# Window attention: k projected and normed ahead of q, and its scaling moved from VectorE to GpSimd

## The chip, the cores and the metric

The program runs on one core of one Trainium2 chip. The time is device time in microseconds (us) for one execution of the whole program, from start to end; smaller is better. The kernel before has a median of 3028.08 us over 3 runs (3024.53 to 3029.25).

## The reference

A network of four blocks on 4096 tokens of 256 features, float32: a long convolution, a mixture of eight experts, attention within chunks of 64 tokens, and two layers of window attention with a gated feed-forward part. Only the window attention is touched. For each of its two layers (x is [4096, 256], 8 heads of 64):

```
h = shift_token(x)
q, k, v = split(h @ wqkv)            # each [4096, 8 heads, 64]
q = q / |q| * q_scale ; k = k / |k| * k_scale      # norm per token and head
q, k = rotary(q, k)                  # turn by position, with a growing/shrinking scale
sim = 8 * q k^T  over the token's window of 128 and the window before it, masked
o = softmax(sim) v
x = x + o @ wo
```

## The kernel before

The kernel writes its engines' programs out by hand: for each stage there is one function per engine (`sync`, `gpsimd`, `scalar`, `vector`, `tensor`), and each runs its own list in order. Semaphores counted per tile (`Count`, `wait`, lines 25 to 45) join them. `tile_pairs` (line 134) runs a body over pairs of tiles: the first and last pair written out, those between in a loop of the engine. A tile is a window of 128 tokens; there are 32 per layer, 64 in all.

The rotation commutes with the division by the norm, so q and k are turned first and divided later. Of tile t+1, all of this is done while tile t is still in its softmax:

- TensorE projects q, k and v (`project`, line 565, a=0 for q and a=1 for k; `project_v`). ScalarE squares q and k out of PSUM (`square`, line 359).
- VectorE turns q or k (`rotate`, line 439: a product with the cosines on line 447, one with the sines on line 450, their sum on line 460), sums the squares of q and k in one instruction and holds them over a floor (`norms`, lines 467 and 471).
- GpSimd raises the sums to the power -1/2, for k and then for q (line 338). Behind this it scales the next tile's rotary table (line 331).
- VectorE multiplies the turned k by its inverse norm (`normalise_k`, line 477). The inverse norm of q is used only later: in the softmax's bias (line 500) and as the scale of the exponential (line 384).
- TensorE transposes q (`turn_q`, line 591) and the scaled k (`turn_k`, line 599); ScalarE and VectorE copy them to SBUF (lines 369 and 484).

Of tile t itself TensorE makes the scores in two halves (`scores`, line 612), VectorE adds the mask and takes the row's top (line 494), ScalarE makes the exponentials (line 384), TensorE transposes the probabilities, four heads' pairs in turn (`pT_pair`, line 627), and multiplies them by v (`values`, line 640). The softmax's totals are inverted (line 506), transposed (`turn_inv`, line 649), copied by ScalarE (line 396), written to DRAM and read back spread over the partitions by SyncE's queue (`spread`, lines 286 and 290), and multiplied into the output of tile t in the middle of tile t+1 (`scale_o`, line 512). Then follow the output projection (line 654) and the residual (line 518).

The lists around the change, of one tile t:

- VectorE: mask pairs 0 and 1, `scale_o`(t-1), mask pairs 2 and 3, turn q, norms of both, residual(t-1), invert totals, turn k, scale k, copy of k's transposes.
- TensorE: scores half 0, project q, scores half 1, transposes of pair 0, project k, pair 1, output projection(t-1), transpose q, pair 2, transpose inverse totals, pair 3, project v, transpose k, values, transposes of x(t+2).
- SyncE: reload x for t+2, store y(t-1), load the residual's x, then write the inverse totals and read them back twice, once per half of the partitions.

Of the kernel before, what the change touches and what calls it, by code (L numbers as in the profile page):

```python
# [15 lines left out]
P = 128  # L16
# [151 lines left out]
def window_attention(s, banks, ident, w_qkv, w_o, weights_in, rotary, mask_dram, inv_rows):  # L168
# [43 lines left out]
    def at_layer(layer, s, before, x_in, x_out, qk_scale, prefetch):  # L212
# [10 lines left out]
        rot_ready, squared, normed2 = c("rot_ready"), c("squared", 2), c("normed2")  # L223
        norm_floor, norm_inv = c("norm_floor"), c("norm_inv", 2)
# [5 lines left out]
        y_ps, y_done = c("y_ps"), c("y_done")  # L230

# [13 lines left out]
        def sync(sp):  # L245
# [52 lines left out]
            spread(0, 0, 0)  # L298
            with sp.Fori(0, TILES // 2 - 2) as i:
                step(i * 2 + 1, 1)  # L300
                spread(i * 2 + 1, 1, i)
                step(i * 2 + 2, 0)
                spread(i * 2 + 2, 0, i + 1)
            step(TILES - 3, 1)
            spread(TILES - 3, 1, TILES // 2 - 2)
# [3 lines left out]
            spread(TILES - 2, 0, TILES // 2 - 1)  # L309
            store(TILES - 2, 0)  # L310
            spread(TILES - 1, 1, TILES // 2 - 1)
# [4 lines left out]
        def gpsimd(pool):  # L316
            for q in (rot_ready, norm_inv):
                q.prime(pool)
# [9 lines left out]
            def tile(t, u, i):  # L328
# [21 lines left out]
        def scalar(act):  # L350
# [8 lines left out]
            def square(t, a):  # L359

                wait(act, normed2, t - 1)
                wait(act, qk_ps, t, a + 1)
# [37 lines left out]
            for a in (0, 1):  # L400
                square(0, a)
# [2506 lines left out]
```

## Time and profile before

| | |
|---|---|
| median of 3 runs | 3028.08 us |
| the profiled execution's own time | 3028.55 us |
| its span, first to last instruction | 3026.7 us |
| TensorE busy | 2655.9 us (88%) |
| VectorE busy | 1570.7 us (52%) |
| ScalarE busy | 1142.5 us (38%) |
| GpSimd busy | 568.3 us (19%) |
| mean granted TensorE clock | 0.949 |

The window attention is two stretches, from 1443 to 1975 us and from 2233 to 2772 us after the span's start. Times in rows of the timeline are microseconds from the span's start; L12 is line 12 of the kernel before. A row of the timeline may merge several equal instructions (x4); its first number is the first one's start, its second their time together. PE is TensorE, DVE VectorE, ACT ScalarE, POOL GpSimd, SPq SyncE's queue of DMA commands.

### The profile page before, as it was taken

The numbers are of one execution on the slowest core, as the hardware profiler recorded it, in microseconds if no ns is written. First come the engines' busy times: TensorE is split into PE (matmuls) and PEld (weight loads), VectorE is DVE, ScalarE is ACT, GpSimd is POOL, SyncE is SP. The second block draws the span as 40 slices with busy tenths as digits, with TensorE's granted clock in tenths as the row PEclk, the third lists the DMA queues.
The fourth block names the chain that finished last, engine by engine and source line by source line (L and its number), as shares of the span: only waits on it lengthen the run. The fifth ranks groups of instructions, "written<-read, shape, count | busy, mean of one in ns | idle before, by whom it ended". The sixth has DMA issues, their size and how long they took to land. (4 is left out here: it accounts for less than half of the span.)

```text
span 3026.7 us, 60870 instructions
## 1 busy us (share of the span) xinstructions
PE 2655.9 (88%) x20086; PEld 1929.4 (64%) x20087; DVE 1570.7 (52%) x4355; ACT 1142.5 (38%) x2676; POOL 568.3 (19%) x545
## 2 busy tenths in 40 slices
PE   3886786799999956999899999899989999998998
PEld 1456676699999954887455555555645555555555
DVE  4765453411111135999577777633337777774443
ACT  1660022022222213665456556521125655663111
POOL 0000020122222210111222222211112222222121
PEclk9998985699999987999899999999989999999999
DMA  2007735255555553222211111211121111111211
GB/s 60 28 14 240 210 119 171 84 185 178 181 181 178 186 181 132 69 69 83 67 55 49 55 57 49 68 53 53 35 68 54 50 55 57 49 53 58 66 56 38
DMA packets 237089, 279.58 MB, mean 92 GB/s; under 512 B 21850, under 2 KB 211123, under 8 KB 236854
## 3 DMA queue, kind: packets, MB, share of 16 engines
q1 hardware_dynamic: 213164, 240.35, 25.2%
q10 hardware_dynamic: 16906, 18.88, 2.1%
q0 software_dynamic: 6912, 18.88, 2.0%
q8 instruction: 72, 1.18, 0.2%
q14 instruction: 35, 0.29, 0.0%
HBM read 237.37 MB, written 40.67 MB: 92 GB/s over the span
## 5 line engine op out<-in xcount | busy, mean ns | idle before, releaser
L338 POOL TENSOR_TENSOR win_inv_norm<-win_norm,win_minus_half 128x8 f32<-128x8 f32 x128 | 228.7, 1805 | 745.9 <-DVE win_norm L471 745.9
L384 ACT ACTIVATE win_probs<-win_masked,win_bias,win_inv_norm 128x256 f32<-128x256 f32 x512 | 303.2, 595 | 101.7 <-DVE win_bias L500 101.7
L1061 PE MATMUL last_ps<-ffn_hT,last_w_up 128*128 128x512 f32 (+1 forms) x704 | 304.8, 592 | 0.1
L2584 PEld LDWEIGHTS expert_ps_h<-expert_xT,first_high 128*128 128x128 f32 x2304 | 270.5, 193 | 5.5 <-issue 1.9
L2584 PE MATMUL expert_ps_h<-expert_xT,first_high 128*128 128x128 f32 x2304 | 271.0, 276 | 1.3 <-DVE expert_xT L2548 0.7
L2603 PE MATMUL expert_ps_y<-first_low,expert_hT 128*128 x1152 | 260.4, 379 | 0.0
L494 DVE CUSTOM_DVE_ANT_0 win_masked<-last_ps,win_mask 128x256 f32<-128x256 f32 x512 | 196.2, 420 | 120.5 <-issue 99.1
L572 PE MATMUL last_ps<-last_w_qkv,win_hT 128*128 128x512 f32 x512 | 253.3, 619 | 1.2 <-issue 0.7
L1061 PEld LDWEIGHTS last_ps<-ffn_hT,last_w_up 128*128 128x128 f32 (+1 forms) x704 | 132.5, 188 | 162.8 <-issue 162.0
L2603 PEld LDWEIGHTS expert_ps_y<-first_low,expert_hT 128*128 128x128 f32 x1152 | 213.3, 190 | 26.1
L2536 ACT ACTIVATE expert_hT<-expert_ps_h 128x512 f32<-128x512 f32 x144 | 86.1, 598 | 283.4 <-PE expert_ps_h L2584 283.4
L1045 PE MATMUL last_ps<-last_w_down,ffn_hidden 128*128 128x256 f32 x768 | 174.4, 381 | 5.5 <-DVE ffn_hidden L993 5.5
L1045 PEld LDWEIGHTS last_ps<-last_w_down,ffn_hidden 128*128 128x128 f32 x768 | 143.7, 190 | 36.6 <-DVE ffn_hidden L993 11.1
L2548 DVE COPY expert_xT<-expert_ps_x 128x256 f32<-128x256 f32 x72 | 30.6, 425 | 255.2 <-PE expert_ps_x L2573 255.2
L921 ACT ACTIVATE ffn_act_g<-last_ps,ffn_bias_up 128x512 f32<-128x512 f32 x80 | 55.0, 687 | 281.8 <-PE last_ps L1061 281.8
L627 PE MATMUL last_ps<-last_ident,win_probs 128*128 128x128 f32 x1024 | 160.4, 280 | 0.0
L993 DVE SCALAR_TENSOR_TENSOR ffn_hidden<-last_ps,ffn_bias_up,ffn_act_g 128x512 f32<-128x512 f32 x96 | 71.8, 748 | 169.6 <-ACT ffn_act_g L921 169.6
L612 PE MATMUL last_ps<-win_kT,win_qT 64*128 64x256 f32 x1024 | 147.1, 406 | 10.9 <-DVE win_top L494 10.5
L391 ACT COPY win_pT<-last_ps 128x512 f32<-128x512 f32 x256 | 148.3, 579 | 21.6 <-PE last_ps L627 21.5
L627 PEld LDWEIGHTS last_ps<-last_ident,win_probs 128*128 128x128 f32 x1024 | 116.6, 142 | 59.4 <-issue 48.8
L572 PEld LDWEIGHTS last_ps<-last_w_qkv,win_hT 128*128 128x128 f32 x512 | 89.6, 195 | 88.4 <-issue 88.4
L2559 DVE COPY expert_y<-expert_ps_y 128x256 f32<-128x256 f32 x72 | 30.6, 425 | 217.8 <-PE expert_ps_y L2603 217.8
(264 smaller groups left out, 4718.0 us busy)
## 6 DMA issues: line engine op xcount, KB each, us to landing
first_high<-expert_up SPq DMA_DIRECT2D x72, 1024.0 KB, 5.1
first_low<-taps_by_start SPq DMA_DIRECT2D x32, 576.0 KB, 5.7
first_low<-taps_by_start ACTq DMA_DIRECT2D x32, 576.0 KB, 5.3
win_inv_wide<-inv_rows SPq DMA_DIRECT2D x128, 128.0 KB, 2.9
first_low<-expert_down SPq DMA_DIRECT2D x8, 1024.0 KB
first_low<-out_rows SPq DMA_DIRECT2D x16, 512.0 KB, 8.8
win_rot<-rotary SPq DMA_DIRECT2D x64, 128.0 KB, 2.2
inner<-win_y SPq DMA_DIRECT2D x64, 128.0 KB, 1.7
```

Of the source, the lines that this page charges most:

```text
L338: pool.tensor_tensor(inv_norm[u][:, a, :], norm2[:, a, :], minus_half[:, :], ALU.pow)\
L384: act.activation(probs[:, p % 2, j, :], masked[:, p % 2, j, :], ACT.Exp, bias=bias[:, p, j:j + 1], scale=inv_norm[u][:, 0, h:h + 1], accum ...
L391: act.copy(pT[:, p, :, :], ps_T[:, p % 2, :, :]).then_inc(pT_sb.sem, 1)
L494: dve.tensor_tensor_reduce(out=masked[:, p % 2, j, :], in0=ps_s[:, j, p % 2, :], in1=mask[:, which, :, :].rearrange("p a k -> p (a k)"), s ...
L572: mm = pe.matmul(ps_qk[:, a, :], hT[u][:, k, :], w_qkv[:, k, a * INNER:(a + 1) * INNER], start=(k == 0), stop=(k == KT - 1))
L612: mm = pe.matmul(ps_s[:, j, p % 2, :], qT[half, p, :], kT[half, p, :, :].rearrange("d a k -> d (a k)"), start=True, stop=True)
L627: mm = pe.transpose(ps_T[:, p % 2, n, :], probs[:, p % 2, n // 2, (n % 2) * P:(n % 2 + 1) * P], ident[:, :])
L1045: mm = pe.matmul(ps_y[b][:, (n % 2) * DIM:(n % 2 + 1) * DIM], hidden[:, f, n * P:(n + 1) * P], w_down[:, f, :], start=(f == 0), stop=(f == ...
L1061: mm = pe.matmul(bank[0:m, f % 2, :], w_up[:, k, cols:cols + m], hT[:, k, :], start=(k == 0), stop=(k == KT - 1))
L2536: act.activation(hT[u][:, 4 * n:4 * n + 4, :], ps_h[:, u, n, :].rearrange("p (f t) -> p f t", f=4), ACT.Gelu)\
L2584: mm = pe.matmul(ps_h[:, u, n, f * P:(f + 1) * P], w_up[u][:, k, cols], xT[u][:, k, :], start=(k == 0), stop=(k == KT - 1))
L2603: mm = pe.matmul(ps_y[:, u, 0:DIM], hT[u][:, f, :], w_down[:, bass.ds((expert * FT + f) * DIM, DIM)], start=(f == 0), stop=(f == FT - 1))
```

## The change

On each engine k takes the place ahead of q. The norms are made one at a time. The scaling of k leaves VectorE; GpSimd does it between the power of k and the power of q. On TensorE the transposes of q and of the inverse totals go behind the projection of v. On SyncE the writing of the inverse totals goes ahead of the store and the load. The core of the diff:

```diff
+        def turn(a):
+            return 2 - a
...
-            def spread(t, u, pair):
-                wait(sp, inv_sb, t)
-                wait(sp, oT_done, t - 2)
+            def write_inverse(t, u):
+                wait(sp, oT_done, t - 2)
+                wait(sp, inv_sb, t)
                 sp.dma_start(inv_rows[u], inv_turned[u][:, :]).then_inc(inv_stored[u], DMA)
+            def spread(u, pair):
                 sp.wait_ge(inv_stored[u], (pair + 1) * DMA)
...
-            def step(t, u):
+            def step(t, u, pair):
                 reload(t, u)
+                write_inverse(t, u)
                 store(t - 1, 1 - u)
                 load_res(t + 1, 1 - u)
+                spread(u, pair)
...
-            step(TILES - 3, 1)
-            spread(TILES - 3, 1, TILES // 2 - 2)
+            step(TILES - 3, 1, TILES // 2 - 2)
+            write_inverse(TILES - 2, 0)
             store(TILES - 3, 1)
             load_res(TILES - 1, 1)
             yield
-            spread(TILES - 2, 0, TILES // 2 - 1)
+            spread(0, TILES // 2 - 1)
...
-                wait(pool, norm_floor, t)
-                wait(pool, k_done, t - 2)
-                wait(pool, exp_done, t - 2)
-                for a in (1, 0):
+                def inverse(a):
+                    wait(pool, norm_floor, t, turn(a))
                     pool.tensor_tensor(inv_norm[u][:, a, :], norm2[:, a, :], minus_half[:, :], ALU.pow)\
                         .then_inc(norm_inv.sem, 1)
+                wait(pool, exp_done, t - 2)
+                inverse(1)
+                wait(pool, norm_inv, t, 1)
+                wait(pool, turned_done, t, 1)
+                wait(pool, kT_ps, t - 1)
+                pool.tensor_tensor(k_turned[:, :, :], turned[:, 1, :, :],
+                                   inv_norm[u][:, 1, :].unsqueeze(2).to_broadcast([P, HEADS, HEAD_DIM]), ALU.mult)\
+                    .then_inc(k_done.sem, 1)
+                inverse(0)
...
                 if more:
-                    square(t + 1, 0)
+                    square(t + 1, 1)
                 pT_copy(t, 0)
                 exps(t, u, 2)
                 if more:
-                    square(t + 1, 1)
+                    square(t + 1, 0)
                 pT_copy(t, 1)
                 exps(t, u, 3)
+                pT_copy(t, 2)
+                pT_copy(t, 3)
+                turned_inv(t, u)
                 if more:
                     turned_q(t + 1)
-                pT_copy(t, 2)
-                turned_inv(t, u)
-                pT_copy(t, 3)
...
-            def norms(t):
-                wait(dve, squared, t)
-                wait(dve, norm_inv, t - 1)
-                dve.reduce_sum(norm2[:, :, :].rearrange("p a h -> p (a h)"),
-                               squares[:, :, :].rearrange("p a (h d) -> p (a h) d", h=HEADS), axis=AX_X)\
+            def norm(t, a):
+                wait(dve, squared, t, turn(a))
+                wait(dve, norm_inv, t - 1, turn(a))
+                dve.reduce_sum(norm2[:, a, :], squares[:, a, :].rearrange("p (h d) -> p h d", h=HEADS), axis=AX_X)\
                     .then_inc(normed2.sem, 1)
...
                 if more:
+                    rotate(t + 1, 1 - u, 1)
+                    norm(t + 1, 1)
                     rotate(t + 1, 1 - u, 0)
-                if more:
-                    norms(t + 1)
+                invert_total(t, u)
                 if not first(t):
                     add_residual(t - 1, 1 - u, i + u - 1)
-                invert_total(t, u)
                 if more:
-                    rotate(t + 1, 1 - u, 1)
-                    normalise_k(t + 1, 1 - u)
+                    norm(t + 1, 0)
                     turned_k(t + 1, 1 - u)
...
                 scores(t, 0)
                 if more:
-                    project(t + 1, 1 - u, 0)
+                    project(t + 1, 1 - u, 1)
                 scores(t, 1)
                 pT_pair(t, 0, more)
                 if more:
-                    project(t + 1, 1 - u, 1)
+                    project(t + 1, 1 - u, 0)
                 pT_pair(t, 1, more)
                 if not first(t):
                     project_out(t - 1)
-                if more:
-                    turn_q(t + 1)
                 pT_pair(t, 2, more)
-                turn_inv(t, u)
                 pT_pair(t, 3, more)
                 if more:
                     project_v(t + 1, 1 - u)
+                turn_inv(t, u)
+                if more:
+                    turn_q(t + 1)
                     turn_k(t + 1)
                 values(t)
```

VectorE's rows of one tile in the loop, from the last bias of the softmax to the copy of k's transposes (win_by_cos, win_by_sin and win_turned are the rotation's two products and their sum, win_norm the sums of squares). Before:

```order
L500 SCALAR_TENSOR_TENSOR win_bias<-win_top,win_inv_norm 128x2
L447 TENSOR_TENSOR win_by_cos<-last_ps,win_rot_s 128x512
L450 TENSOR_TENSOR win_by_sin<-last_ps,win_rot_s 128x512
L460 TENSOR_TENSOR win_turned<-win_by_cos,win_by_sin 128x512
L467 TENSOR_REDUCE win_norm<-win_squares 128x16
L471 TENSOR_TENSOR win_norm<-win_norm,win_floors 128x16
L518 TENSOR_TENSOR win_y<-last_ps,win_x_res 128x256
L506 RECIPROCAL win_inv_total<-win_total 128x8
L447 TENSOR_TENSOR win_by_cos<-last_ps,win_rot_s 128x512
L450 TENSOR_TENSOR win_by_sin<-last_ps,win_rot_s 128x512
L460 TENSOR_TENSOR win_turned<-win_by_cos,win_by_sin 128x512
L477 TENSOR_TENSOR win_k_turned<-win_turned,win_inv_norm 128x512
```

With the change:

```order
L508 SCALAR_TENSOR_TENSOR win_bias<-win_top,win_inv_norm 128x2
L464 TENSOR_TENSOR win_by_cos<-last_ps,win_rot_s 128x512
L467 TENSOR_TENSOR win_by_sin<-last_ps,win_rot_s 128x512
L477 TENSOR_TENSOR win_turned<-win_by_cos,win_by_sin 128x512
L484 TENSOR_REDUCE win_norm<-win_squares 128x8
L487 TENSOR_TENSOR win_norm<-win_norm,win_floors 128x8
L464 TENSOR_TENSOR win_by_cos<-last_ps,win_rot_s 128x512
L467 TENSOR_TENSOR win_by_sin<-last_ps,win_rot_s 128x512
L477 TENSOR_TENSOR win_turned<-win_by_cos,win_by_sin 128x512
L514 RECIPROCAL win_inv_total<-win_total 128x8
L526 TENSOR_TENSOR win_y<-last_ps,win_x_res 128x256
L484 TENSOR_REDUCE win_norm<-win_squares 128x8
```

The first turn and the first norm are now k's; the multiplication by the inverse norm is gone, and the reciprocal of the totals stands behind both turns.

GpSimd's rows of one tile in the loop. Before:

```order
L331 TENSOR_TENSOR win_rot_s<-win_rot,win_scales 128x256
L338 TENSOR_TENSOR win_inv_norm<-win_norm,win_minus_half 128x8 x2
```

With the change:

```order
L340 TENSOR_TENSOR win_rot_s<-win_rot,win_scales 128x256
L345 TENSOR_TENSOR win_inv_norm<-win_norm,win_minus_half 128x8
L353 TENSOR_TENSOR win_k_turned<-win_turned,win_inv_norm 128x512
L345 TENSOR_TENSOR win_inv_norm<-win_norm,win_minus_half 128x8
```

The multiplication of k, 128 x 512, now stands between the two powers.

TensorE's rows of one tile, from the output projection to the values, as written out in the first pair (win_turned is the turned q, win_probs the probabilities). Before:

```order
L654 MATMUL last_ps<-last_w_o,win_oT 128x256 x4
L591 MATMUL last_ps<-last_ident,win_turned 128x128 x4
L627 MATMUL last_ps<-last_ident,win_probs 128x128 x4
L649 MATMUL last_ps<-last_ident,win_inv_total 8x128
L627 MATMUL last_ps<-last_ident,win_probs 128x128 x4
L580 MATMUL last_ps<-last_w_qkv,win_hT 128x512 x2
L599 MATMUL last_ps<-last_ident,win_k_turned 128x128 x4
```

With the change:

```order
L659 MATMUL last_ps<-last_w_o,win_oT 128x256 x4
L632 MATMUL last_ps<-last_ident,win_probs 128x128 x8
L587 MATMUL last_ps<-last_w_qkv,win_hT 128x512 x2
L654 MATMUL last_ps<-last_ident,win_inv_total 8x128
L598 MATMUL last_ps<-last_ident,win_turned 128x128 x4
L606 MATMUL last_ps<-last_ident,win_k_turned 128x128 x4
```

The transposes of q and of the inverse totals now stand behind the projection of v, directly ahead of those of k.

## Rows read from the trace of the kernel before

**Rows 1.** Busy time in the second layer's loop: stretch, its length, engines, granted clock.
```profile
2313.00:2731.00 418.00, 388.26 (x2472) 244.13 (x2472) 299.04 (x962) 246.57 (x676) 108.43 (x78) 1.00 0.18 53
```
**Rows 2.** Timeline of TensorE, two tiles in a row, second layer: start, time, instruction.
```profile
2490.22 1.14 PE L612 MATMUL last_ps<-win_kT,win_qT 64*128 64x256 f32 x8
...
2503.21 0.65 PE L599 MATMUL last_ps<-last_ident,win_k_turned 128*128 128x128 f32 x4 [0.25 <-DVE win_k_turned L477]
...
2506.06 1.13 PE L612 MATMUL last_ps<-win_kT,win_qT 64*128 64x256 f32 x8
...
2516.60 0.27 PE L649 MATMUL last_ps<-last_ident,win_inv_total 128*8 128x128 f32 x1 [0.71 <-DVE win_inv_total L506]
...
2517.25 1.88 PE L580 MATMUL last_ps<-last_w_qkv,win_hT 128*128 128x512 f32 x4
2519.51 0.65 PE L599 MATMUL last_ps<-last_ident,win_k_turned 128*128 128x128 f32 x4 [0.37 <-DVE win_k_turned L477]
...
2522.36 0.49 PE L612 MATMUL last_ps<-win_kT,win_qT 64*128 64x256 f32 x2
```
**Rows 3.** Timeline of VectorE, the same two tiles, cut to the steps used.
```profile
2498.41 1.21 DVE L467 TENSOR_REDUCE win_norm<-win_squares 128x16 f32<-128x1024 f32 x1
...
2501.61 0.69 DVE L460 TENSOR_TENSOR win_turned<-win_by_cos,win_by_sin 128x512 f32<-128x512 f32 x1
...
2509.54 0.69 DVE L512 TENSOR_TENSOR win_oT<-last_ps,win_inv_wide 128x512 f32<-128x512 f32 x1
...
2512.32 0.16 DVE L500 SCALAR_TENSOR_TENSOR win_bias<-win_top,win_inv_norm 128x2 f32<-128x2 f32 x1
2512.60 0.69 DVE L447 TENSOR_TENSOR win_by_cos<-last_ps,win_rot_s 128x512 f32<-128x512 f32 x1
...
2513.98 0.69 DVE L460 TENSOR_TENSOR win_turned<-win_by_cos,win_by_sin 128x512 f32<-128x512 f32 x1
2514.59 1.21 DVE L467 TENSOR_REDUCE win_norm<-win_squares 128x16 f32<-128x1024 f32 x1
2515.83 0.17 DVE L471 TENSOR_TENSOR win_norm<-win_norm,win_floors 128x16 f32<-128x16 f32 x1
...
2517.90 0.70 DVE L460 TENSOR_TENSOR win_turned<-win_by_cos,win_by_sin 128x512 f32<-128x512 f32 x1 [0.21 <-issue]
2518.69 0.69 DVE L477 TENSOR_TENSOR win_k_turned<-win_turned,win_inv_norm 128x512 f32<-128x512 f32 x1
```
**Rows 4.** Timeline of GpSimd, both powers of the two tiles.
```profile
2500.08 3.72 POOL L338 TENSOR_TENSOR win_inv_norm<-win_norm,win_minus_half 128x8 f32<-128x8 f32 x2 [12.04 <-DVE win_norm L471]
...
2516.25 3.24 POOL L338 TENSOR_TENSOR win_inv_norm<-win_norm,win_minus_half 128x8 f32<-128x8 f32 x2 [11.76 <-DVE win_norm L471]
```
**Rows 5.** Groups by shape: instruction, count, busy us, mean ns of one, idle us before.
```profile
L331 POOL TENSOR_TENSOR win_rot_s<-win_rot,win_scales 128x256 f32<-128x256 f32 x64 | 46.5, 727 | 5.0 <-DMA win_scales<-qk_scale 4.9
L883 POOL TENSOR_TENSOR ffn_x<-ffn_x,ffn_x_outer 128x1024 f32<-128x1024 f32 x8 | 18.9, 2356 | 0.6
L1423 DVE TENSOR_TENSOR chunk_scores<-chunk_scores,chunk_top 128x1024 f32<-128x1024 f32 x32 | 39.2, 1225 | 1.1
```
**Rows 6.** Line 338 alone: shortest, median and longest in ns, first and last start.
```profile
L338 POOL TENSOR_TENSOR win_inv_norm<-win_norm,win_minus_half x128: 1635/1637/2125, 1451.5 to 2742.3; 128x8 f32<-128x8 f32 x128
```
**Rows 7.** Timeline of SyncE's queue, inverse totals of a tile, and around the second-last tile.
```profile
2517.56 0.30 SPq L286 DMA_DIRECT2D inv_rows<-win_inv_turned  x1
2519.39 1.26 SPq L290 DMA_DIRECT2D win_inv_wide<-inv_rows  x2
...
2741.81 0.38 SPq L803 DMA_DIRECT2D ffn_x<-inner  x1
...
2749.10 1.40 SPq L820 DMA_DIRECT2D ffn_bias_down<-b  x1
...
2753.84 1.24 SPq L290 DMA_DIRECT2D win_inv_wide<-inv_rows  x2
```
**Rows 8.** Line 290, from issue to landing.
```profile
DMA to landing us min/median/max: 2.8/2.9/4.0
```

More of the change, by code:

```diff
@@ L291, in spread @@
                                  rows.to_broadcast([HEAD_DIM, PAIRS, P])).then_inc(inv_spread[u], DMA)
-            def step(t, u):
+            def step(t, u, pair):
                 reload(t, u)
+                write_inverse(t, u)
                 store(t - 1, 1 - u)
                 load_res(t + 1, 1 - u)
-            spread(0, 0, 0)
+                spread(u, pair)
+            write_inverse(0, 0)
+            spread(0, 0)
             with sp.Fori(0, TILES // 2 - 2) as i:
[L300 to L303, printed above, removed]
-            step(TILES - 3, 1)
-            spread(TILES - 3, 1, TILES // 2 - 2)
+                step(i * 2 + 1, 1, i)
+                step(i * 2 + 2, 0, i + 1)
+            step(TILES - 3, 1, TILES // 2 - 2)
+            write_inverse(TILES - 2, 0)
             store(TILES - 3, 1)
@@ L316, in gpsimd @@
         def gpsimd(pool):
-            for q in (rot_ready, norm_inv):
+            for q in (rot_ready, norm_inv, k_done):
                 q.prime(pool)
@@ L359, in square @@
             def square(t, a):
-                wait(act, normed2, t - 1)
-                wait(act, qk_ps, t, a + 1)
+                wait(act, normed2, t - 1, turn(a))
+                wait(act, qk_ps, t, turn(a))
                 act.activation(squares[:, a, :], ps_qk[:, a, :], ACT.Square, scale=(0.125, 1.0)[a])\
@@ L399, in scalar @@
             turned_h(0, 0)
-            for a in (0, 1):
+            for a in (1, 0):
                 square(0, a)
@@ L432, in vector @@
         def vector(dve):
-            for q in (normed2, norm_floor, cos_done, sin_done, turned_done, k_done, kT_sb, s_masked, bias_done,
+            for q in (normed2, norm_floor, cos_done, sin_done, turned_done, kT_sb, s_masked, bias_done,
                       inv_done, oT_done, y_done):
@@ L439, in rotate @@
             def rotate(t, u, a):
-                wait(dve, squared, t, a + 1)
+                wait(dve, squared, t, turn(a))
                 wait(dve, rot_ready, t)
-                wait(dve, turned_done, t - 1, a + 1)
+                wait(dve, turned_done, t - 1, turn(a))
                 H2 = HEAD_DIM // 2
@@ L453, in rotate @@
                     .then_inc(sin_done.sem, 1)
-                wait(dve, cos_done, t, a + 1)
-                wait(dve, sin_done, t, a + 1)
+                wait(dve, cos_done, t, turn(a))
+                wait(dve, sin_done, t, turn(a))
                 if a == 0:
@@ L518, in add_residual @@
                 dve.tensor_tensor(y[u][:, :], ps_y, x_res[u][:, :], ALU.add).then_inc(y_done.sem, 1)
+            rotate(0, 0, 1)
+            norm(0, 1)
             rotate(0, 0, 0)
-            norms(0)
-            rotate(0, 0, 1)
-            normalise_k(0, 0)
+            norm(0, 0)
             yield
@@ L566, in project @@
                 wait(pe, hT_sb, t)
-                wait(pe, squared, t - 1, a + 1)
-                wait(pe, sin_done, t - 1, a + 1)
+                wait(pe, squared, t - 1, turn(a))
+                wait(pe, sin_done, t - 1, turn(a))
                 if a == 0:
@@ L584, in turn_q @@
             def turn_q(t):
-                wait(pe, turned_done, t, 1)
+                wait(pe, turned_done, t)
                 if first(t):
@@ L588, in turn_q @@
                 else:
-                    wait(pe, pT_sb, t - 1, 2)
+                    wait(pe, pT_sb, t - 1)
                 for n in range(PAIRS):
@@ L621, in pT_pair @@
                     wait(pe, hT_sb, t + 1 if more else t)
-                elif p == 2 or not more:
+                else:
                     wait(pe, pT_sb, t, p - 1)
-                else:
-                    wait(pe, qT_sb, t + 1)
                 for n in range(4):
@@ L647, in turn_inv @@
                 if not last(t):
-                    wait(pe, sin_done, t + 1, 1)
+                    wait(pe, sin_done, t + 1)
                 pe.transpose(ps_qk[0:HEADS, 0, 0:P], inv_total[u][:, :], ident[:, :]).then_inc(inv_ps.sem, 1)
@@ L663, in tensor @@
                 before.read(pe, 0)
-            for a in (0, 1):
+            for a in (1, 0):
                 project(0, 0, a)
```

19 lines of the change are left out of this document (7 added, 12 removed).

## The prediction

> **What bounds the kernel now.** I began with the busy times by stretch. In the loop of the second layer the granted clock is 1.00, TensorE is busy 388 of 418 us, the other engines far less [rows 1]. That looks like a kernel bound by TensorE, but its ends are modelled and overlap, so the next view is the timeline of two tiles in a row. A tile runs from one first half of scores to the next: 15.84 us (2490.22 to 2506.06), then 16.30 us (2506.06 to 2522.36), together 32.14 us, and this repeats through both layers: a short and a long tile [rows 2]. In both, TensorE stands idle ahead of the transposes of k (line 599) until VectorE has scaled k; it then takes 2.85 us from there to the next tile's scores (2503.21 to 2506.06, 2519.51 to 2522.36). So the tile's length is the moment at which the scaled k is there, plus 2.85. I read VectorE's list to see what makes that moment. After the last bias it runs without a real pause: turn q, norms of both, residual, reciprocal, turn k, scale k [rows 3]. The scaled k is done at 2518.69 + 0.69 = 2519.38, and TensorE starts 0.13 later. GpSimd's two powers run beside the turn of k and are not waited for: k's is over at 2516.25 + 1.64 = 2517.89 [rows 4, 6]. What costs time is thus the order: k's chain stands behind all of q's on VectorE.
>
> **The change, part by part (long tile).**
> The turn of k takes the place of q's, with the same shapes, so its sum is done when the norm now starts, at 2514.59 [rows 3]. The norm of k alone has 512 instead of 1024 elements. From 1024 to 512 elements another VectorE instruction goes from 1.23 to 0.69 us, a fall of 0.53 [rows 3, 5], so I take 1.21 - 0.53 = 0.68. With the pause of 0.03 and the 0.17 of the floor, k's sum of squares is ready at 2515.47 instead of 2516.00.
> The power starts 0.25 after the floor as now (2516.00 to 2516.25), at 2515.72, and ends 1.64 later at 2517.36.
> The scaling on GpSimd is an operation that the trace doesn't show at this size. From 256 to 1024 elements a GpSimd product or sum goes from 0.73 to 2.36 us [rows 5]; on the line between, 512 elements take 1.27 us. The bounds are these two rows, 0.73 and 2.36; I take 1.27, since both are plain two-input instructions of GpSimd, and one that repeats an operand has no row at this size. A GpSimd instruction that waits for the one before it starts 0.08 after it (0.6 us idle over 8 [rows 5]), so the product could start at 2517.44.
>
> Now the place where two engines meet. After k's floor VectorE turns q: 0.12 of pause (as between bias and cosines), 1.38 to the start of the sum, 0.69 for it [rows 3], so q's sum runs from 2516.97 to 2517.66. Such a sum and a GpSimd instruction get in each other's way in this trace: in the short tile the two powers take 3.72 us, in the long one 3.24, and the longest power takes 2.13 instead of 1.64 [rows 4, 6]; the pair of 3.72 ended at 2503.80, 1.50 after the sum of 2501.61 to 2502.30, as if its second power had begun to read only then [rows 3, 4]. So I let the product read from 2517.66 on; of its 1.27 about 0.14 (1.64 - 1.50) lie before the reading, and it ends at 2517.66 + 1.13 = 2518.79. TensorE follows at 2518.92, where it now starts at 2519.51: **0.59 us less**.
> In the short tile the norm starts at 2498.41 [rows 3]. The same steps give the floor at 2499.29, q's sum until 2501.48, the product's end at 2502.61 and TensorE at 2502.74 instead of 2503.21: **0.47 us less**.
> Together 1.06 us per pair. Every tile but the last of a layer prepares the next, and the first tile of each layer fills the pipe in another rhythm, so I count 60 tiles, 30 pairs: 31.8 us.
>
> What must not be late instead:
> - TensorE ahead of k's transposes. Its wait of 0.71 for the reciprocal [rows 2] no longer stands ahead of the projection of v, and the transposes of q don't either, so the projection starts ahead of today's 2517.25 by up to these 0.71 + 0.65 and, by the 0.6 that pair 3's exponentials may cost, no less than about 0.7; it is over by 2518.4. The reciprocal ends some 0.1 after q's sum, 2517.8; then 0.27 for the inverse and 0.65 for q [the time of four transposes, rows 2], at most 2518.75. That is before 2518.92, by little. If TensorE were late by that chain the gain would shrink by the difference alone.
> - The second norm (0.68), the second floor and q's power come after the product. They end near 2521; the next tile's first bias, which needs them, comes over 3 us later. VectorE's list grows by 0.68 + 0.68 - 1.21 + 0.17 and loses 0.69, so it doesn't grow.
> - SyncE. The inverse totals are transposed at 2517.8 instead of 2516.60, so 1.2 later. The write was issued at 2517.56 and read back from 2519.39 on [rows 7]. Now the write goes ahead of store and load, near 2518.6, and is read back near 2520.4; the second read, 0.6 behind it, lands 2.9 after its issue (at most 4.0 [rows 8]), at 2523.9 to 2525.0. Its reader in the next tile is at 2509.54 + 16.30 - 0.59 = 2525.25 [rows 3, 2]. Hidden, with 1.3 us to spare on the median, 0.2 on the longest.
> - At each layer's end the feed-forward part's loads occupy this queue from 2741.81 to 2750.50, and only then come the write, its landing and the read at 2753.84 [rows 7]. With the write ahead of the loads the read may follow them at once: 3.3 us less. Against it the loads begin later, by the 1.2 of the inverse and by about 1.1 for three commands of 0.3 to 0.4. I take 1.0 per layer, between 0 and 3.3.
>
> The sum: 31.8 + 2.0 = 33.8. The profiled execution took 3028.6 us, 0.5 above the median of the runs; 3028.6 - 33.8 = 2994.8, so **2995 us**.
>
> The Trainium skill speaks against this step: "GPSIMD Engine Reference", section 4.1 (Engine selection), says to leave elementwise products to VectorE, GpSimd being about twice as slow with two inputs. The trace agrees in the rate: 1024 elements take 2.36 us there and 1.23 on VectorE [rows 5]. By its factor of 1.96 the product would take 1.36 and the sum would come out 5 us higher; the rule looks at the instruction alone, not at the queue that it leaves.
>
> **The rivals.**
> *The product is slow (slower than before).* The operand of inverse norms is read 64 times over per head; if that, or VectorE's reading beside it, slows GpSimd, k comes later. Place: between the powers. The gain per tile is 0.53 on average, so it decides from 1.27 + 0.53 = 1.80 us on. At the upper row, 2.36, each tile loses 0.56 - 60 x 0.56 = 34 us, less 2: 3060. Against it: the GpSimd rows lie on one line whatever runs beside them. Chance 0.09, with times of 3035 to 3060.
> *The product goes first (slower).* If q's sum came after the start of the product, it would be the sum that waits. The sum starts 0.12 + 1.38 = 1.50 after k's floor, the product 0.25 + 1.64 + 0.08 = 1.97; it decides from a delay of 0.47 on VectorE. Then the sum ends 1.97 + 1.27 + 0.69 = 3.93 after the floor, and reciprocal (0.1), inverse (0.27) and q's transposes (0.65) put k's at 4.95: 2520.42 instead of 2519.51 in the long tile, 2504.24 instead of 2503.21 in the short one. That is 1.94 per pair, 58 us: 3085. For it: the power shows that the two do exclude each other. Against: VectorE has nothing to wait for in this stretch. Chance 0.06. The Trainium skill has this as a rule ("SBUF — State Buffer", Who interferes with whom: a VectorE instruction with two SBUF inputs and a GpSimd instruction that reads SBUF share a port, and the first to start keeps it). By that rule the order of starts is all that matters; the 3.72 against 3.24 us agree.
> *Half the gain.* TensorE's chain of inverse and q, or waits that the loop's registers add ahead of the product, take 0.2 to 0.4 of a tile's 0.53: 3008 to 3022. Chance 0.13.
> *Nothing comes of it.* The inverse totals' way through DRAM lands late and the next tile's output scaling waits for what was gained. The 0.2 us to spare on the longest landing speak for it, the 1.3 on the median against: 3022 to 3034. Chance 0.08.
>
> **How the numbers follow.** My forecast has 0.64: 2986 to 3008, from a product of 1.1 to 1.45 us and 0 to 3.3 us per layer's end. With half the gain that makes 0.77 for 2986 to 3022; to reach 0.8 I go down to 2983 and up to 3030. About 0.2% (6 us) is what a measurement of this kernel can tell from no change. Faster by more: 0.64 + 0.13 = 0.77; within it: 0.08; slower: 0.09 + 0.06 = 0.15.
>
> **What would show it.** In the changed profile GpSimd's product should take near 1.27 us (1.13 behind q's sum), start within 0.3 us of the sum's end, and k's transposes should still wait for it, at about 12.9 and 12.5 us after the tile's first scores instead of 13.45 and 12.99. The tile pair should last about 31.1 us, and the line 512 should wait for no DMA in the loop. The forecast is wrong if k's transposes wait for q's, if q's sum waits for the product, if the pair is above 32, or if the product takes more than 1.8 us.

## The result, and the profile after

| | before | after |
|---|---|---|
| median, us | 3027.70 (3024.53 to 3029.25, 4 runs) | 2977.76 (2973.73 to 2982.54, 4 runs) |
| profiled execution: span, us | 3026.7 | 2976.7 |
| pair of tiles in the loop (median), layer 0 / layer 1, us | 32.12 / 32.13 | 30.43 / 30.56 |
| from the last tile's first scores of layer 0 to the first of layer 1, us | 290.7 | 290.9 |
| from the last tile's first scores of layer 1 to the end, us | 280.5 | 282.1 |

The ratio is 0.9837 (95% interval 0.9820 to 0.9854): 50 us faster. The forecast was 2995 with a range from 2983 to 3030. The direction and the place were right; the gain is half as large again as forecast, and the time lies below the range.

The loop of the second layer, by stretch (columns as in [rows 1]):

```profile
2266.00:2665.00 399.00, 392.90 (x2504) 247.29 (x2498) 287.51 (x989) 249.19 (x676) 137.70 (x106) 1.00 0.19 56
```

TensorE's granted clock is 1.00 (2.4 GHz) as before, and TensorE is now busy 392.9 of 399.0 us (98%, its ends being modelled) where it was busy 93% [rows 1]. TensorE over the same two tiles as [rows 2]:

```profile
2451.31 1.13 PE L619 MATMUL last_ps<-win_kT,win_qT 64*128 64x256 f32 x8
...
2460.84 1.88 PE L587 MATMUL last_ps<-last_w_qkv,win_hT 128*128 128x512 f32 x4
2462.73 0.27 PE L654 MATMUL last_ps<-last_ident,win_inv_total 128*8 128x128 f32 x1
2462.85 0.65 PE L598 MATMUL last_ps<-last_ident,win_turned 128*128 128x128 f32 x4
2463.52 0.65 PE L606 MATMUL last_ps<-last_ident,win_k_turned 128*128 128x128 f32 x4
...
2466.37 1.13 PE L619 MATMUL last_ps<-win_kT,win_qT 64*128 64x256 f32 x8
...
2478.35 0.65 PE L598 MATMUL last_ps<-last_ident,win_turned 128*128 128x128 f32 x4
2479.02 0.65 PE L606 MATMUL last_ps<-last_ident,win_k_turned 128*128 128x128 f32 x4
...
2481.87 0.49 PE L619 MATMUL last_ps<-win_kT,win_qT 64*128 64x256 f32 x2
```

In this layer the short tile lasts 15.06 us and the long one 15.50. The transposes of k (now line 606) start 12.21 and 12.65 us after the tile's first scores; before it was 12.99 and 13.45 [rows 2], and 12.52 and 12.86 were forecast. From there to the next scores it is still 2.85 us. The idle time of 0.25 and 0.37 us in front of them is gone from the records. They still wait a little: had they followed q's transposes (line 598) in the rhythm of a chain without waits, where four start 0.49 after the four before them (first experiment), they would have begun at 2463.34 and 2478.84, so 0.18 us earlier in each tile.

VectorE and GpSimd in the short tile (after [rows 3, 4]), and GpSimd in the long one:

```profile
2459.51 0.68 DVE L484 TENSOR_REDUCE win_norm<-win_squares 128x8 f32<-128x512 f32 x1
2460.22 0.17 DVE L487 TENSOR_TENSOR win_norm<-win_norm,win_floors 128x8 f32<-128x8 f32 x1
2460.42 0.69 DVE L464 TENSOR_TENSOR win_by_cos<-last_ps,win_rot_s 128x512 f32<-128x512 f32 x1
2461.02 0.68 DVE L467 TENSOR_TENSOR win_by_sin<-last_ps,win_rot_s 128x512 f32<-128x512 f32 x1
2461.80 0.69 DVE L477 TENSOR_TENSOR win_turned<-win_by_cos,win_by_sin 128x512 f32<-128x512 f32 x1
2462.41 0.20 DVE L514 RECIPROCAL win_inv_total<-win_total 128x8 f32<-128x8 f32 x1
```

```profile
2460.47 1.64 POOL L345 TENSOR_TENSOR win_inv_norm<-win_norm,win_minus_half 128x8 f32<-128x8 f32 x1 [9.43 <-DVE win_norm L487]
2462.18 1.21 POOL L353 TENSOR_TENSOR win_k_turned<-win_turned,win_inv_norm 128x512 f32<-128x512 f32 x1
2463.76 1.64 POOL L345 TENSOR_TENSOR win_inv_norm<-win_norm,win_minus_half 128x8 f32<-128x8 f32 x1 [0.37 <-DVE win_norm L487]
...
2475.86 1.64 POOL L345 TENSOR_TENSOR win_inv_norm<-win_norm,win_minus_half 128x8 f32<-128x8 f32 x1 [9.76 <-DVE win_norm L487]
2477.57 1.32 POOL L353 TENSOR_TENSOR win_k_turned<-win_turned,win_inv_norm 128x512 f32<-128x512 f32 x1
```

Line 353 of the kernel after, shortest, median and longest in ns:

```profile
L353 POOL TENSOR_TENSOR win_k_turned<-win_turned,win_inv_norm x64: 1043/1210/1562, 1450.6 to 2691.0; 128x512 f32<-128x512 f32 x64
```

The product starts at 2462.18, while q's sum is still running (2461.80 to 2462.49), and ends at 2463.39: 0.90 us behind the end of the sum. Its start varies from tile to tile and its length with it (1.21 here, 1.32 in the long tile, 1.56 at the longest), but in all 64 tiles it ends 0.898 to 0.905 us after the sum. So the two do exclude each other, as the prediction took it; only what the product needs behind the sum is 0.90 and not 1.13.

At the layer's end, SyncE's queue around the second-last tile (after [rows 7]); the first scores of this tile are at 2680.26:

```profile
2692.06 0.29 SPq L290 DMA_DIRECT2D inv_rows<-win_inv_turned  x1
...
2693.36 1.76 SPq L808 DMA_DIRECT2D ffn_x<-inner  x1
...
2701.78 0.36 SPq L825 DMA_DIRECT2D ffn_bias_down<-b  x1
2702.19 1.25 SPq L297 DMA_DIRECT2D win_inv_wide<-inv_rows  x2
```

The read of the inverse totals is issued 21.93 us after the first scores (2702.19), where it was 22.84 before. But it lands 4.4 to 4.6 us after its issue, where the read of [rows 7] took 2.9. The load of the DMA engines, in tenths of 40 slices, differs: before (2752 to 2757 us) they are idle when the read is issued at 2753.84, with the change (2702 to 2706) they are still busy with the loads.

```profile
DMA  4454321000000000000000000045655567654210
DMA  9999999999999999999999999999999999977675
```

Its reader on VectorE, before (line 512) and with the change (line 520):

```profile
2757.35 0.69 DVE L512 TENSOR_TENSOR win_oT<-last_ps,win_inv_wide 128x512 f32<-128x512 f32 x1 [8.05 <-DMA win_inv_wide<-inv_rows]
2707.40 0.69 DVE L520 TENSOR_TENSOR win_oT<-last_ps,win_inv_wide 128x512 f32<-128x512 f32 x1 [9.66 <-DMA win_inv_wide<-inv_rows]
```

Over the whole run this line waits for this DMA in two places before and in four with the change (us in all, times):

```profile
  DMA win_inv_wide<-inv_rows: 12.9, 2
  DMA win_inv_wide<-inv_rows: 16.2, 4
```

All of them are at the two layers' ends; none is in the loop.

### The profile page after: what moved, and what is told of

The parts are those of the page before. It is cut to its first block and busy times, and to the rows that moved or that the text cites. A ratio compares the mean times of both kernels' runs of the same rounds, so it can differ in the third digit from the quotient of the medians.

```text
span 2976.7 us, 61007 instructions
## 1 busy us (share of the span) xinstructions
PE 2657.0 (89%) x20086; PEld 1925.5 (65%) x20087; DVE 1542.4 (52%) x4419; ACT 1148.5 (39%) x2676; POOL 627.0 (21%) x609
## 5 line engine op out<-in xcount | busy, mean ns | idle before, releaser
L345 POOL TENSOR_TENSOR win_inv_norm<-win_norm,win_minus_half 128x8 f32<-128x8 f32 x128 | 209.5, 1636 | 634.5 <-DVE win_norm L487 634.1
L2541 ACT ACTIVATE expert_hT<-expert_ps_h 128x512 f32<-128x512 f32 x144 | 86.0, 598 | 283.3 <-PE expert_ps_h L2589 283.3
L2553 DVE COPY expert_xT<-expert_ps_x 128x256 f32<-128x256 f32 x72 | 30.6, 425 | 255.2 <-PE expert_ps_x L2578 255.2
L2518 POOL DMA_INDIRECT out_rows<-expert_y,first_choice_of x72 | 71.1, 988 | 360.8 <-DVE expert_y L2564 360.8
```

The source lines that it names most:

```text
L2541: act.activation(hT[u][:, 4 * n:4 * n + 4, :], ps_h[:, u, n, :].rearrange("p (f t) -> p f t", f=4), ACT.Gelu)\
```

## The experiments

Two theories were set against each other first. **A:** the gain comes from the order on VectorE (k's turn and norm ahead of q's), and the scaling on GpSimd is a cost in it. **B:** the gain comes from taking the scaling off VectorE.

### The order kept, the scaling back on VectorE

```
             def gpsimd: tile
                 inverse(1)
-                wait(pool, norm_inv, t, 1)
-                wait(pool, turned_done, t, 1)
-                wait(pool, kT_ps, t - 1)
-                pool.tensor_tensor(k_turned, turned[:, 1], inv_norm[u][:, 1] repeated, ALU.mult)
                 inverse(0)
             def vector: tile
                 invert_total(t, u)
+                if more:
+                    normalise_k(t + 1, 1 - u)
                 if not first(t):
                     add_residual(t - 1, 1 - u, i + u - 1)
```

> The whole change, but k is scaled on VectorE again, between the reciprocal of the totals and the residual. Theory A (the gain is the order on VectorE: k's turn and one norm ahead, residual and q's norm out of the chain; GpSimd's product always ends 0.90 us behind q's sum): k's product then ends about 0.1 + 0.1 + 0.69 = 0.8 to 0.9 us behind q's sum, a pair of tiles lasts 30.3 to 30.6 us and the time is 2970 to 2980 us. Theory B (the gain is the instruction that leaves VectorE, 0.69 us a tile): k's transposes come about 0.7 us later in a tile, the pair lasts 31.5 to 32 us, the time is 3005 to 3025 us.

Measured: 2966.58 us (2961.49 to 2973.30, 4 runs), ratio to before 0.9807 (0.9784 to 0.9829). VectorE's q sum and the scaling behind it:

```profile
2428.57 0.69 DVE L472 TENSOR_TENSOR win_turned<-win_by_cos,win_by_sin 128x512 f32<-128x512 f32 x1
2429.29 0.64 DVE L488 TENSOR_TENSOR win_k_turned<-win_turned,win_inv_norm 128x512 f32<-128x512 f32 x1
```

TensorE:

```profile
2429.62 0.65 PE L604 MATMUL last_ps<-last_ident,win_turned 128*128 128x128 f32 x4
2430.11 0.60 PE L612 MATMUL last_ps<-last_ident,win_k_turned 128*128 128x128 f32 x4
```

On VectorE k is ready at 2429.93, 0.67 us behind q's sum, before TensorE asks for it: k's transposes follow q's after 0.49 without a wait. The pair is near 30.1 us. Theory B falls: it needed a pair of 31.5 or more. Theory A was too cautious: pair and time lie below its ranges (30.3 to 30.6 and 2970 to 2980), since the product stands 0.67 behind the sum and not 0.8 to 0.9. By the medians this is 11 us faster than the change, by the ratios to the kernel before 9 (the two intervals overlap between 0.982 and 0.983). The pairs are clearer: 0.35 us shorter in layer 0 and 0.45 in layer 1. The two layer ends are 1.6 and 1.5 us longer than with the change in this one profile; why is open. So the move to GpSimd gives nothing in the loop; it costs what k's transposes still wait for. The Trainium skill says the same of the instruction ("GPSIMD Engine Reference", section 4.1, Engine selection: elementwise work on VectorE); the two rows for it are 0.64 us on VectorE and 1.04 alone on GpSimd (below).

### GpSimd's product with a plain operand

```
+                pool.memset(plain[:, :, :], 1.0)
...
                 pool.tensor_tensor(k_turned[:, :, :], turned[:, 1, :, :],
-                                   inv_norm[u][:, 1, :].unsqueeze(2).to_broadcast([P, HEADS, HEAD_DIM]), ALU.mult)
+                                   plain[:, :, :], ALU.mult)
```

> GpSimd multiplies k by a plain 128x512 tile of ones in SBUF instead of the 8 inverse norms repeated 64 times; the division of k by its norm is left out of the result by that. Theory A (a repeated operand is cheaper to read than a plain one, so the line through the plain rows was too high): the product ends 1.10 to 1.15 us behind q's sum instead of 0.90, the pair lasts 31.0 us. Theory B (any product of this size is that fast): 0.90 behind the sum, pair of 30.55 us.

Measured: 2990.71 us (one run). The product's line, and one product with the sum ahead of it:

```profile
L355 POOL TENSOR_TENSOR win_k_turned<-win_turned,win_plain x64: 1267/1442/1791, 1449.6 to 2703.2; 128x512 f32<-128x512 f32 x64
```

```profile
2470.56 0.69 DVE L479 TENSOR_TENSOR win_turned<-win_by_cos,win_by_sin 128x512 f32<-128x512 f32 x1
```

```profile
2470.94 1.44 POOL L355 TENSOR_TENSOR win_k_turned<-win_turned,win_plain 128x512 f32<-128x512 f32 x1
```

With a plain operand the shortest product takes 1.267 us and this one ends at 2472.38, 1.13 behind the sum's end at 2471.25: to the hundredth what the prediction had read off the line between 256 and 1024 elements. The operand that repeats one number per head over 64 elements is 0.23 us cheaper. Theory A holds. The time goes up by 13 us with the plain operand by the medians (18 by the ratios), the pairs to 30.9 and 31.0 us.

Not every repeated operand is cheaper. The kernel before has a GpSimd sum, line 878, whose second operand is a row of 256 numbers used four times over:

```profile
L878 POOL TENSOR_TENSOR ffn_x<-ffn_x,ffn_bias_down 128x1024 f32<-128x1024 f32 x16 | 37.6, 2348 | 77.6 <-DVE ffn_normed L954 77.6
```

It takes 2.35 us, as the plain sum of [rows 5] (2.36). What saved time here is one number held over neighbouring elements.

### The product ahead of q's sum

```
                     norm(t + 1, 1)
-                    rotate(t + 1, 1 - u, 0)
                 invert_total(t, u)
                 if not first(t):
                     add_residual(t - 1, 1 - u, i + u - 1)
                 if more:
+                    rotate(t + 1, 1 - u, 0)
                     norm(t + 1, 0)
```

> VectorE makes the reciprocal and the residual between k's norm and q's turn, so that q's sum would start about 2.1 us behind k's floor, after GpSimd's product has started (1.8 behind it). Theory A (the two exclude each other and the first to start keeps the port until it ends): the product takes 1.04 us, q's sum shows an idle gap of 0.5 to 0.9 us ahead of it and starts where the product ends; k's transposes wait for q's, tile 0.6 to 1.1 us longer, time 3015 to 3045 us. Theory B (only GpSimd gives way): q's sum starts without a gap and the product is longer than 1.5 us; tile 0.3 to 0.6 us longer, 2995 to 3015 us.

Measured: 3012.07 us (one run), a pair of 31.58 us. GpSimd's product and q's sum, in a long tile and then in a short one:

```profile
2471.16 1.04 POOL L353 TENSOR_TENSOR win_k_turned<-win_turned,win_inv_norm 128x512 f32<-128x512 f32 x1
...
2487.03 1.54 POOL L353 TENSOR_TENSOR win_k_turned<-win_turned,win_inv_norm 128x512 f32<-128x512 f32 x1
```

```profile
2471.26 1.48 DVE L477 TENSOR_TENSOR win_turned<-win_by_cos,win_by_sin 128x512 f32<-128x512 f32 x1
...
2486.97 0.69 DVE L477 TENSOR_TENSOR win_turned<-win_by_cos,win_by_sin 128x512 f32<-128x512 f32 x1
```

In the long tile the product starts 0.10 us ahead of the sum: it takes its bare 1.04, and the sum takes 1.48 in place of 0.69 and ends 0.54 behind the product. In the short tile the sum starts 0.06 us ahead: it takes 0.69, and the product takes 1.54. So whichever starts first runs undisturbed, and the other one's record becomes longer; no idle time shows it. That is the rule the prediction cited from the Trainium skill ("SBUF — State Buffer", Who interferes with whom), now with both orders in one trace. The time lies 3 us under the range expected for theory A, and so in that of theory B; the rows decide: a sum of 1.48 us behind a product of 1.04 is not B. The idle gap that A expected ahead of the sum isn't there.

It does not hold for the whole length of every GpSimd instruction. In the long tile of the kernel before the second power starts at 2517.85 and lasts until 2519.49 [rows 4, 6]; k's sum starts 0.05 us behind it, and is over at 2518.60 [rows 3]. The prediction had counted these 3.24 us as agreeing.

### SyncE's order as before

```
             def step(t, u, pair):
                 reload(t, u)
-                write_inverse(t, u)
                 store(t - 1, 1 - u)
                 load_res(t + 1, 1 - u)
+                write_inverse(t, u)
                 spread(u, pair)
...
-            write_inverse(TILES - 2, 0)
             store(TILES - 3, 1)
             load_res(TILES - 1, 1)
             yield
+            write_inverse(TILES - 2, 0)
             spread(0, TILES // 2 - 1)
```

> The whole change, but SyncE's queue as before: store and load ahead of the write of the inverse totals, and at a layer's end the write behind the loads of the feed-forward part. Theory A (hidden in the loop; matters at the end of a layer only): pair of 30.55 us as with the change, second-last tile's output scaling 0 to 3 us later in each layer, 2977 to 2984 us. Theory B (the inverse totals come so late in the new order that the earlier write is needed): line 512's reader waits for the landing in the loop, pair of 30.8 us or more, 2986 us or more.

Measured: 2980.69 us (2978.49 to 2986.67, 4 runs), ratio to before 0.9865 (0.9842 to 0.9887), not to be told from the change by its time. The pairs are those of the change, 30.42 and 30.55 us, so theory A holds for the loop. Line 520 waits for the DMA in more places than the four of the change:

```profile
  DMA win_inv_wide<-inv_rows: 19.7, 8
```

Five of the eight lie ahead of the last two tiles of a layer, with 0.2 to 0.6 us each and 1.5 us in all. In the second-last tiles the scaling comes 2.0 and 0.3 us later, and the two layer ends are 1.2 and 1.3 us longer than with the change. That the earlier write shortens them is not shown: the first, second, third and sixth experiments, one profile each, keep it, and their ends go from 290.1 to 292.5 and from 281.8 to 283.6 us (292.1 and 283.3 here). For what makes the ends longer than before, the trace points to another part of the change, which no run undoes: the residual stands behind q's turn, so the store that waits for it, and the loads of the next stage behind this store, come later in the tile (store issued 11.3 us after the tile's first scores here, 9.85 before).

### The scaling on GpSimd in the old order

```
 (against the kernel before)
-                for a in (1, 0):
-                    pool.tensor_tensor(inv_norm[u][:, a], norm2[:, a], minus_half, ALU.pow)
+                inverse(1)
+                wait(pool, norm_inv, t, 1)
+                wait(pool, turned_done, t)
+                wait(pool, kT_ps, t - 1)
+                pool.tensor_tensor(k_turned, turned[:, 1], inv_norm[u][:, 1] repeated, ALU.mult)
+                inverse(0)
...
                     rotate(t + 1, 1 - u, 1)
-                    normalise_k(t + 1, 1 - u)
                     turned_k(t + 1, 1 - u)
```

> The kernel before with one thing changed: k's scaling sits on GpSimd directly behind the power of k, q's power behind it; the order of q and k, the norm in one piece, TensorE's, ScalarE's and SyncE's orders stay. Theory A (the gain is the order, and the move to GpSimd costs): k's sum is VectorE's last work there, so the product starts 0.08 us behind it (12.16 and 12.61 us behind the tile's first scores) and takes its bare 1.04 us, ending at 13.20 and 13.65 where VectorE's scaling ended at 12.86 and 13.32; k's transposes 0.3 us later per tile, a pair 0.7 us longer (32.8, range 32.5 to 33.1), the time about 3048 us (3036 to 3058). Theory B (taking the scaling off VectorE gives the gain by itself): the pair is shorter than 32.1 us and the time under 3020 us.

Measured: 3039.43 us (one run; the kernel before beside it 3024.31), a pair of 32.69 us. The product's line and one product:

```profile
L344 POOL TENSOR_TENSOR win_k_turned<-win_turned,win_inv_norm x64: 1042/1042/1046, 1447.5 to 2753.1; 128x512 f32<-128x512 f32 x64
```

```profile
2508.31 1.04 POOL L344 TENSOR_TENSOR win_k_turned<-win_turned,win_inv_norm 128x512 f32<-128x512 f32 x1 [0.75 <-DVE win_turned L468]
```

With none of the tile's VectorE work beside it the product takes 1.042 to 1.046 us, all 64 times. In the old order it stands behind k's sum on the path, and the kernel is 15 us slower. The move alone is a loss, of the size that theory A gave (a pair of 32.5 to 33.1, 3036 to 3058 us); it holds from this side too.

### The norm in one piece

```
-            def norm(t, a):
-                dve.reduce_sum(norm2[:, a, :], squares[:, a, :] ...)
-                dve.tensor_tensor(norm2[:, a, :], norm2[:, a, :], floors[:, a, :], ALU.max)
+            def norms(t):
+                dve.reduce_sum(norm2[:, :, :] ..., squares[:, :, :] ...)
+                dve.tensor_tensor(norm2[:, :, :], norm2[:, :, :], floors[:, :, :], ALU.max)
...
                     rotate(t + 1, 1 - u, 1)
-                    norm(t + 1, 1)
+                    norms(t + 1)
                     rotate(t + 1, 1 - u, 0)
...
-                    norm(t + 1, 0)
                     turned_k(t + 1, 1 - u)
```

> The change with one part undone: one reduction over the squares of q and k and one floor, behind k's turn, in place of two. Theory A (what stands ahead of q's sum on VectorE sets the pair): the reduction takes 1.21 us in place of 0.68, so q's turn and the product behind it come 0.53 us later in each tile (sum of q 11.0 to 11.7, product ending 12.6 in the short tile; 11.5 to 12.2 and 13.1 in the long one), a pair 1.06 us longer (31.5; 31.3 to 31.6), the time about 3011 us (3003 to 3016). Theory B (only the place of k ahead of q counts, and the cut of the norm is off the path): the pair stays within 0.2 us of 30.5 and the time within 5 us of 2978.

Measured: 3002.81 us (one run), a pair of 31.33 us. The q sum of a short tile and the product behind it:

```profile
2479.71 0.69 DVE L477 TENSOR_TENSOR win_turned<-win_by_cos,win_by_sin 128x512 f32<-128x512 f32 x1
```

```profile
2480.19 1.11 POOL L353 TENSOR_TENSOR win_k_turned<-win_turned,win_inv_norm 128x512 f32<-128x512 f32 x1
```

The product ends at 2481.30, again 0.90 behind the sum's end at 2480.40, though it now starts 0.21 ahead of that end and not 0.31. Against the median of the change the time is 25 us longer (28 by the ratios): cutting the norm in two is worth about half of the whole gain. Theory A holds; the step is smaller than expected (0.78 in layer 1 and 0.89 in layer 0 in place of 1.06 per pair, the time 0.2 us under the range), because q's turn now follows the longer floor without the pause that it has in the change (in layer 1, 0.03 in the short tile and 0.14 in the long one).

No run undoes the orders of TensorE or ScalarE alone. q's sum now ends 11.18 us after the short tile's first scores, where it ended 8.27 us after them before, so with the old place of q's transposes TensorE would have to wait longer for q: that is argued, and what each part gives alone is not shown.

### The spread ahead of the next stage's loads, alone and with the scaling on VectorE

```
             load_res(TILES - 1, 1)
+            spread(0, TILES // 2 - 1)
             yield
-            spread(0, TILES // 2 - 1)
             store(TILES - 2, 0)
```

> The change with one line of SyncE moved: the spread of the second-last tile's inverse sums is issued ahead of the loads of the next stage, not behind them. Theory A (at a layer's end the last tile waits for this spread, which stands behind the loads of the next stage in SyncE's queue): its read goes out some 8 us earlier in layer 1, VectorE's wait in front of the scaling of that tile's output falls from 9.7 us to under 2, from 5.6 to under 2 in layer 0, the two layer ends together 8 to 14 us shorter, the time 2966 us (2962 to 2972); the loop's pair stays 30.4 to 30.6. Theory B (the next stage then waits for its own loads, which come later): the last tile is shorter, but the next stage begins no sooner, and the time stays within 3 us of 2978.

> The same move of the spread, with k's scaling on VectorE between the reciprocal and the residual (the change with the scaling where the first experiment had it). Theory A (the two gains lie at different places and add): a pair of 30.1 us and layer ends as in the version before it, so 2955 us (2950 to 2962). Theory B (they overlap): not under 2963 us.

Measured, the move alone: 2965.29 us (2960.36 to 2968.10, 4 runs), ratio to before 0.9805 (0.9790 to 0.9820). SyncE's queue in the second layer's second-last tile (first scores at 2667.58), and what line 520 waits for:

```profile
2679.39 0.29 SPq L290 DMA_DIRECT2D inv_rows<-win_inv_turned  x1
...
2680.61 2.67 SPq L297 DMA_DIRECT2D win_inv_wide<-inv_rows  x2
2683.42 0.51 SPq L808 DMA_DIRECT2D ffn_x<-inner  x1
```

```profile
  DMA win_inv_wide<-inv_rows: 2.3, 2
```

The reader's waits fall from 16.2 us to 2.3. The layer ends become 3.9 and 5.5 us shorter (287.0 and 276.5), as theory A gave it (8 to 14 together). By the two ratios to before it is 0.0032 of 3026, so about 10 us, though the two intervals touch at 0.9820.

Measured, both together: 2951.99 us (2947.37 to 2956.49, 5 runs), ratio to before 0.9760 (0.9745 to 0.9774). The gains add (theory A: 2950 to 2962). This is the fastest version here: its interval lies wholly below that of the change. In its loop the pair lasts 30.08 and 30.11 us, as in the first experiment.

## Why the prediction was wrong

**Right.** What bounds a tile: the moment of the scaled k, plus 2.85 us; the 2.85 did not move. The steps on VectorE: k's floor ends 9.08 us (2460.39) after the short tile's first scores and 9.41 after the long one's; 9.07 and 9.41 were forecast. The mutual exclusion of sum and product, the sum being first. TensorE's chain of inverse and q: not late, though by only 0.18 us. SyncE in the loop: no wait. No rival came: the product is not slow, it does not go first, and nothing is lost on the inverse totals' way inside the loop.

**The step that failed is the product's size.** The prediction put: "on the line between, 512 elements take 1.27 us ... I take 1.27, since both are plain two-input instructions of GpSimd, and one that repeats an operand has no row at this size." The number is right for a plain operand (1.267 in the second experiment) and wrong for this one (1.042 in the fifth). Behind q's sum that is 0.90 in place of 1.13. The other term that was off is the pause ahead of q's cosines: 0.12 was taken from another place. It is 0.03 in the short tile. In the long one it is 0.03 in layer 0 (first two rows) and 0.14 in layer 1 (last two):

```profile
1649.71 0.17 DVE L487 TENSOR_TENSOR win_norm<-win_norm,win_floors 128x8 f32<-128x8 f32 x1
1649.91 0.69 DVE L464 TENSOR_TENSOR win_by_cos<-last_ps,win_rot_s 128x512 f32<-128x512 f32 x1
...
2475.61 0.17 DVE L487 TENSOR_TENSOR win_norm<-win_norm,win_floors 128x8 f32<-128x8 f32 x1
2475.92 0.69 DVE L464 TENSOR_TENSOR win_by_cos<-last_ps,win_rot_s 128x512 f32<-128x512 f32 x1
```

Added up, with 30 short and 30 long tiles (beyond the forecast, what gave it):

| | forecast, us | measured, us |
|---|---|---|
| short tile | -0.47 | -0.78: 0.23 by the product, 0.09 by the pause |
| long tile, layer 0 | -0.59 | -0.90: 0.23 by the product, 0.09 by the pause |
| long tile, layer 1 | -0.59 | -0.80: 0.23 by the product, less 0.02 by the pause |
| the loops and the tiles between first and last | -31.8 | -49.1 (25.4 and 23.7 by layer) |
| the layers' ends | -2.0 | +1.7 (+0.2 and +1.5) |
| the first tiles of both layers | 0 | -0.5 |
| ahead of the first layer | 0 | -2.1 |
| sum | -33.8 | -50.0 |

The product accounts for 0.23 x 60 = 13.8 us of the 17.3 that the loops gave beyond the forecast, the pause for 0.09 x 45 - 0.02 x 15 = 3.8. Together that is 17.6, all of it within the rounding. Why the pause is longer in layer 1's long tile is open. What lies ahead of the first layer is not touched by the change; in the profiled executions of these kernels the first tile's scores began between 1450 and 1463 us.

**The layers' ends gave no gain.** The prediction put: "3.3 us less. Against it the loads begin later ... I take 1.0 per layer, between 0 and 3.3." In layer 1 the end is 1.5 us longer: the change and the first, second, third and sixth experiments, which keep its code there, have 281.8 to 283.6 us, the kernel before and the fifth experiment 280.5 and 280.9. In layer 0 the +0.2 can't be told from nothing (290.1 to 292.5 against 290.7 and 291.0). The read's issue did come 0.9 us earlier in the tile, as said. But it now goes out 0.05 us behind the last of the loads and not 3.3 behind, and it lands after 4.4 to 4.6 us in place of 2.9 (in layer 0 after 3.8 to 4.0). In the run with SyncE's old order, where the read again stood some 3.5 us behind, it landed after 3.0. The prediction had priced the place in the queue and taken the landing as fixed; and its bounds held no loss, though nothing excluded one. That the loads still under way delay the landing fits the load of the DMA engines shown above, but is argued.

**The range** was too narrow below. Its lower end rested on a product of at least 1.1 us, while the text itself gave 0.73 as the bound and said that the form with a repeated operand had no row. Its arithmetic was off too: a product of 1.1 us and 3.3 us per layer's end give 2994.8 - 10.2 - 4.6 = 2980 and not 2986. The measured time lies outside that as well; with 0.73 it would have been inside.

## What to carry to other kernels

Where an engine runs a list without pauses and another waits for one item of it, move that item's whole chain forward and cut what is shared (here the norm over q and k, half of the gain); moving the last step to a slower, idle engine added nothing here. A product whose operand holds one number over neighbouring elements need not cost what a plain one does: without a row for that very form keep the lower bound in the range. A small transfer that decides a stage's end is better issued ahead of the bulk loads of the next stage in the same queue (about 10 us here).

## What the runs showed of the hardware

- GpSimd's product of 128x512 float32 takes 1.042 to 1.046 us with an operand of 8 numbers per row, each repeated 64 times, and at least 1.267 us with a plain one. A sum of 128x1024 whose operand is a row of 256 used four times is no cheaper than a plain one (2.35 and 2.36 us). VectorE takes 0.64 us for the first form (first experiment; 0.69 in the kernel before).
- Where a VectorE sum and a GpSimd product with their operands in SBUF meet, the one that starts second shows no idle time: its record becomes longer (0.69 to 1.48 us for the sum, 1.04 to 1.56 for the product). The product's end lies 0.90 us behind the sum's, whenever behind the sum's start it started; 0.14 us of its bare 1.04 can thus lie beside the sum. GpSimd's power of 128x8 (1.64 us) did not hold up a sum that started 0.05 us behind it for its length.
- At the end of layer 1 the read of the inverse totals (two commands) lands after 2.9 to 3.0 us when it goes out 3.3 to 3.5 us behind the loads of the next stage, after 4.5 directly behind them, and after 4.2 and 3.4 directly ahead of them (the last two versions; medians of the two commands). At the end of layer 0 the same three are 2.9 to 3.0, 3.9, and 3.0 and 3.4 us.
